# A graph network on one core: SyncE fetches some chunks of two gather passes row by row

## The chip, the cores and the metric

The kernel runs on one core of a Trainium2 chip. The metric is the device time of one execution in microseconds (us). Engines are named as in the profile: PE is TensorE (PEld its weight loads), DVE is VectorE, ACT is ScalarE, POOL is GpSimd and SP is SyncE. SyncE computes nothing; it waits for semaphores, sets others and issues DMAs.

## The reference, cut to what matters

There are 12,500 nodes with 128 features each and 400,000 edges, sorted by dst. Both layers normalise, gather one row of 128 floats for every edge and add rows up by node:

```python
h = relu(layernorm(x))
for _ in range(2):                         # passes one and two
    msgs = h[src] * norm[:, None]
    h = segment_sum(msgs, dst, N); acc += h
x = x + (h0 + acc) / 3
h = relu(layernorm(x))                     # second layer, pass three
msgs = (h @ W[edge_type])[dst] * norm_w    # a table of 16 typed rows for each node
h = segment_sum(msgs, src, N)              # then a layer norm, bias, x @ w_self, residual
```

Passes one and two each fetch 400,000 rows of 512 B from a table of 12,500 rows in device memory, in the order of the edges, and sum them by dst. Pass three does the like with the edges sorted by src inside the kernel, from a table of typed rows.

## The kernel before

**Tiles.** The edges are cut into 3125 chunks of 128 (CHUNKS). Four chunks are a super-chunk (SUP = 4); there are 782 in a pass (SC). GpSimd gathers each chunk with one indirect DMA (L644): 128 rows of the pass's table go to the 128 partitions of one of the 32 slots (SLOTS) of a ring in SBUF (rings, ring3). So the ring holds eight super-chunks. src_t holds the node numbers of the rows, one column for a chunk.

**Summing.** For a step, DVE makes four one-hot tiles that say which edge belongs to which node of a block of 128 nodes, PE multiplies them with the four slots of a super-chunk (super_step, L791), and DVE adds the result to the block's sum (y_step, L1470). A super-chunk that holds the edges of more than one block has more than one step: SUP_STEPS is SC + 97.

**The order of the work around the ring.** Three queues follow each other by semaphores:

- GpSimd issues the gathers of a pass in a row. Ahead of the first chunk of a super-chunk it waits for slot_free, that is, until the super-chunk eight earlier has been used up (L643). A gather adds 16 to rows_gathered of its pair of slots when its data has landed.
- SyncE runs relay_supers (L528 to L540). For super-chunk k it waits until its four gathers have landed (L533) and adds 1 to landed (L534). Then it waits until PE has done the last step of super-chunk k - 1 (L539; the step's number comes from words that are loaded into registers, eight at a time, once in sixteen super-chunks, through several_words, L379), and adds 1 to slot_free (L540).
- PE waits for landed and for the one-hots before a step.

SyncE does these things in order, one after the other. In pass two the sort for pass three is under way on DVE, PE and ACT.

**Other users of SyncE.** Before pass one it loads the inputs (L492 to L515) and two small tables of words (L518, L520). In pass three it runs relay, which also fetches 544 chunks of 128 rows that had been stored early (L559, 64 KB each) and residual rows (L563).

The arrays dimensioned by landing_of and filled (L424 to L437) count what rows_gathered must reach for each super-chunk.

Of the kernel before, what the change touches and what calls it, by code (L numbers as in the profile page):

```python
# [27 lines left out]
I32 = mybir.dt.int32  # L28
# [7 lines left out]
def after(engine, sem, value):  # L36

    if not isinstance(value, int) or value > 0:
        engine.wait_ge(sem, value)
# [46 lines left out]
def build(nc, x, src, dst, etype, ew, weight, alpha, bias, w_self, gamma, beta, out):  # L86
    P = 128
    N, D = x.shape
# [15 lines left out]
    SUP = 4  # L104
    SC = -(-CHUNKS // SUP)
# [19 lines left out]
    SLOTS = 32  # L125
# [17 lines left out]
    BATCH = 8  # L143
    EARLY = list(range(SLOTS + 4, SLOTS + 4 + 3 * 544, 3))
    FETCH_LEAD = 12
    BATCHES = len(EARLY) // BATCH
    STAGES = SLOTS // BATCH
    assert E % P == 0 and D == P and 0 < REST < P and GROUPS * GB == N_BLOCKS
# [2 lines left out]
    assert HALF_SRC % GW == 0 and GC % 4 == 0 and CHUNKS > SLOTS > BEHIND  # L151
    assert len(EARLY) == BATCHES * BATCH and BATCHES > STAGES and ORDER[:2] == [0, 1] and FULL > 2

# [51 lines left out]
    with c:  # L205
        def sb(name, shape, dt=F32):
            return c.enter_context(nc.sbuf_tensor(name, shape, dt))

        def sem(name):
            return c.enter_context(nc.semaphore(name))  # L210

        def several(name, n):
            return [sem(f"{name}_{k}") for k in range(n)]

        def two(name):
            return several(name, 2)

        def dram(name, shape, dt=F32):
            return nc.dram_tensor(name, shape, dt, kind="Internal").ap()

        def sems(names):
# [3 lines left out]
        tabs_d = [dram("gather_table_0", (N_PAD, D)), dram("gather_table_1", (N_PAD, D))]  # L225
# [10 lines left out]
        ring3 = rings[:, :].rearrange("p (s f) -> p s f", f=HW)  # L236
# [43 lines left out]
        reach, sel = sb("reach", [P, P]), sb("sel", [P, 2, P])  # L280
        rest_back = sb("rest_back", [P, SUP])
        spare = work[0:1, 6860:6860 + P]
        words = [sb("words_0", [1, SPANS * P // 2], U16),
                 sb("words_1", [1, (FULL * G_SPANS + L_SPANS) * P // 2], U16)]
        ends = [sb("ends_0", [1, SPANS * P // 2], U16), sb("ends_1", [1, NATW // 2], U16)]
# [14 lines left out]
        below = [work[:, 5120 + k * P:5120 + k * P + EXTRA] for k in range(SORT)]  # L300
# [67 lines left out]
        typed_stored, sums_stored = several("typed_stored", 3), several("sums_stored", 3)  # L368
        y_zeroed, ones_set, blocks_stored, piece_ready = sems("y_zeroed ones_set blocks_stored piece_ready")
        early_stored = several("early_stored", STAGES)  # L370

        s_loaded, out_stored = sem("s_loaded"), sem("out_stored")
        scaled_rows, out_by_dve = sems("scaled_rows out_by_dve")
# [47 lines left out]
        def group(g):  # L421
            return len(pieces[g]), (GC if g < FULL else LC), (GS if g < FULL else LS), g * GC, g * GS

        early_at = {n: r for r, n in enumerate(EARLY)}  # L424
        at_piece = {g: (sum(LC if h == FULL else GC for h in ORDER[:k]), sum(LS if h == FULL else GS for h in ORDER[:k]))
                    for k, g in enumerate(ORDER)}

        filled, landing_of, staging_of = [0] * (SLOTS // 2), [{}, {}, {}], {}
        for p in range(3):
            if p == 2:  # L430
                for r in range(len(EARLY)):
                    filled[r % SLOTS // 2] += 16
                    staging_of[r] = filled[r % SLOTS // 2]
            for n in range(CHUNKS):
                if p < 2:
                    filled[n % SLOTS // SUP * SUP // 2] += 16
                    landing_of[p][n // SUP] = filled[n % SLOTS // SUP * SUP // 2]  # L437
                elif n not in early_at:
                    filled[n % SLOTS // 2] += 16
                    landing_of[p][n // 2] = filled[n % SLOTS // 2]  # L440
# [46 lines left out]
        def _(sp):  # L487
# [40 lines left out]
            def relay_supers(p):  # L528

                for k in range(CREDIT // 16):  # L530
                    sp.sem_inc(landed[p], 16)
                for k in range(SC):
                    sp.wait_ge(rows_gathered[k % SUP_SLOTS * SUP // 2], landing_of[p][k])  # L533
                    sp.sem_inc(landed[p], 1)  # L534
                    m = k - SUP_BEHIND
                    if 0 <= m < SC - SUP_SLOTS:
                        if m % HELD == 0:
                            held = several_words(mybir.EngineType.SP, ends[0], m // HELD)
                        sp.wait_ge(step_summed[p], field(held, m) + (m + 1))  # L539
                        sp.sem_inc(slot_free[p], 1)  # L540

            def relay(p):

# [3 lines left out]
                for n in range(CHUNKS + BEHIND):  # L547
                    if n < CHUNKS and n % 2 == 0:
# [7 lines left out]
                        sp.sem_inc(landed[p], len(pair))  # L556
                    if p == 2 and n + FETCH_LEAD in early_at:
                        r, slot = early_at[n + FETCH_LEAD], (n + FETCH_LEAD) % SLOTS
                        sp.dma_start(ring3[:, slot, 0:D], early_d[r * P:(r + 1) * P, :]) \  # L559
# [30 lines left out]

            for k in range(BATCHES):
                h = k % STAGES * BATCH
# [4 lines left out]
            for k in range(STAGES):  # L597
                sp.wait_ge(early_stored[k], 16 * ((BATCHES - k + STAGES - 1) // STAGES))
            sp.wait_ge(row_loaded, 48)
# [11 lines left out]
        @block.gpsimd  # L611
        def _(pool):
            def rows_at(ap):
                return bass.IndirectOffsetOnAxis(ap=ap, axis=0)

            dst_rows = dst.rearrange("(c e) -> c e", e=P)
            pool.iota(iota_i, pattern=[[1, P]], base=0, channel_multiplier=0).then_inc(iotas_made, 1)
            pool.iota(part_i[:, :], pattern=[[0, 1]], base=0, channel_multiplier=1).then_inc(iotas_made, 1)
            pool.iota(node_i, pattern=[[P, N_BLOCKS]], base=0, channel_multiplier=1).then_inc(iotas_made, 1)
            pool.memset(zero[:, :], 0.0).then_inc(zero_made, 1)  # L620
            pool.memset(ring3[:, :, D:HW], 1.0).then_inc(ones_set, 1)
            need = [pool.value_load(dst[(g + 1) * GC * P - 1:(g + 1) * GC * P].unsqueeze(0), min_val=0, max_val=N - 1)
                    for g in range(piece_of(EARLY[-1]) + 1)]


            pool.wait_ge(chunk_ready, 1)
            for g in range(GROUPS):
                h = g % 3
                after(pool, rows_counted, g - 2)
                for b in range(GB):  # L630
                    pool.indirect_dma_start(drow[:, h, b, :], None, dst_rows,  # L631
                                            rows_at(chunk_u[:, g * GB + b:g * GB + b + 1])) \
                        .then_inc(dst_rows_loaded[h], 16)

            for p in range(2):
                for k in range(RING):
                    pool.wait_ge(table_stored[k], 32 * (p + 1))
                if p == 0:
                    pool.wait_ge(edges_copied, -(-NATC // 4))
                for n in range(CHUNKS):  # L640
                    at = natural_column(n)
                    if n % SUP == 0:
                        after(pool, slot_free[p], n // SUP - SUP_SLOTS + 1)  # L643
                    pool.indirect_dma_start(ring3[:, n % SLOTS, 0:D], None, tabs_d[p], rows_at(src_t[:, at:at + 1])) \  # L644
                        .then_inc(rows_gathered[n % SLOTS // SUP * SUP // 2], 16)


            for r, n in enumerate(EARLY):
                k, g = r // BATCH, piece_of(n)
                if r == 0 or piece_of(EARLY[r - 1]) != g:  # L650
                    pool.wait_ge(blocks_stored, (need[g] >> 7) + 1)
                    pool.sem_inc(piece_ready, 1)
                if r < SLOTS:
                    last = SC - 1 - (SC - 1 - r // SUP) % SUP_SLOTS
                    pool.wait_ge(step_summed[1], last + EXTRA + 1)
                elif r % BATCH == 0:
                    pool.wait_ge(early_stored[k % STAGES], 16 * (k // STAGES))
                pool.indirect_dma_start(ring3[:, r % SLOTS, 0:D].bitcast(I32), None, typed_d,  # L658
                                        rows_at(idx_s[:, column(n):column(n) + 1])) \
                    .then_inc(rows_gathered[r % SLOTS // 2], 16)  # L660
            for n in range(CHUNKS):
                if n < SLOTS and n % BATCH == 0:
                    k = n // BATCH
                    pool.wait_ge(early_stored[k], 16 * ((BATCHES - k + STAGES - 1) // STAGES))
                if n == SLOTS:
                    pool.wait_ge(blocks_stored, N_BLOCKS)
                if n in early_at:
                    continue
                after(pool, slot_free[2], n - SLOTS + 1)
                pool.indirect_dma_start(ring3[:, n % SLOTS, 0:D].bitcast(I32), None, typed_d,  # L670
                                        rows_at(idx_s[:, column(n):column(n) + 1])) \
                    .then_inc(rows_gathered[n % SLOTS // 2], 16)
# [996 lines left out]
```

## Time and profile before

| | |
|---|---|
| Time, median of 3 runs | 11946.05 us (11945.16 to 11946.56) |
| The profiled execution | 11945.95 us |
| its span, first to last instruction | 11944.1 us |
| Busy: PE, DVE, ACT, POOL | 50%, 52%, 9%, 75% |
| DMA moved | 861.82 MB, mean 72 GB/s |
| Share of 16 DMA engines: GpSimd's queue, SyncE's, ScalarE's | 20.1%, 3.1%, 2.9% |
| Passes one and two: first to last gather at L644 | 170.2 to 7995.4 us |

The span is cut into stages by lines: L644 is passes one and two, L658 and L670 are pass three. A duration in the profile is that of the instruction; "issue" as a reason for idle time means that the engine waited for nothing that the profile shows. For SyncE the profile shows the time that an issuing instruction takes on the queue, not the transfer; the time to landing is listed apart.

### The profile page before, as it was taken

The numbers are of one execution on the slowest core, as the hardware profiler recorded it, in microseconds if no ns is written. First come the engines' busy times: TensorE is split into PE (matmuls) and PEld (weight loads), VectorE is DVE, ScalarE is ACT, GpSimd is POOL, SyncE is SP. The second block draws the span as 40 slices with busy tenths as digits, with TensorE's granted clock in tenths as the row PEclk, the third lists the DMA queues.
The fourth block names the chain that finished last, engine by engine and source line by source line (L and its number), as shares of the span: only waits on it lengthen the run. The fifth ranks groups of instructions, "written<-read, shape, count | busy, mean of one in ns | idle before, by whom it ended". The sixth has DMA issues, their size and how long they took to land.

```text
span 11944.1 us, 120239 instructions
## 1 busy us (share of the span) xinstructions
PE 6027.7 (50%) x24339; PEld 5029.5 (42%) x24339; DVE 6172.3 (52%) x23041; ACT 1042.3 (9%) x2772; POOL 8992.4 (75%) x9482
## 2 busy tenths in 40 slices
PE   2444444444444444444455444468166666555655
PEld 2333344444444433334444444444055555444543
DVE  5555555555656555555433222234067776555656
ACT  2011111111111111111000000014000000000001
POOL 6777777777777777777777777777777777777777
PEclk8555555555655555555555555569566666555655
DMA  4222222222222222222222222239532332222222
GB/s 131 53 53 53 53 53 53 53 53 53 53 53 62 65 53 53 53 53 53 53 53 53 58 53 53 58 122 375 154 101 79 79 80 73 53 53 53 53 53 69
DMA packets 574249, 861.82 MB, mean 72 GB/s; under 512 B 164986, under 2 KB 406390, under 8 KB 561030
## 3 DMA queue, kind: packets, MB, share of 16 engines
q0 software_dynamic: 303136, 621.43, 20.1%
q1 hardware_dynamic: 208902, 106.10, 3.1%
q10 hardware_dynamic: 61536, 126.61, 2.9%
q8 instruction: 263, 4.31, 0.1%
q14 instruction: 412, 3.38, 0.1%
HBM read 682.97 MB, written 170.50 MB: 71 GB/s over the span
## 4 chain that ended last, share of the span: by engine, by line
POOL 69%; issue 23%; DMA 6%; PE 1%; SPq 1%; DVE 0%; ACT 0%; DVEq 0%; POOLq 0%; ACTq 0%
POOL rings L644 49%; POOL rings L670 16%; DMA rings<-typed_rows,base 3%; DMA typed_rows<-work 2%; POOL rings L658 2%; SPq L379 1%; POOL walk L631 1%; DMA typed_rows<-base 1%; PE bank L806 1%; PE bank L854 0%; SPq L559 0%; DVE base L1632 0%; DVE O L1569 0%; PE bank L791 0%; DMA tabs<-in_dst 0%
## 5 line engine op out<-in xcount | busy, mean ns | idle before, releaser
L644 POOL DMA_INDIRECT rings<-gather_table,walk x6250 | 5910.9, 946 | 1928.4 <-issue 1904.0
L791 PE MATMUL bank<-rings,O 128*128 x14064 | 3381.7, 420 | 4113.2 <-SPq L534 4066.4
L791 PEld LDWEIGHTS bank<-rings,O 128*128 128x128 f32 x14064 | 2951.4, 312 | 4557.0 <-issue 4556.7
L670 POOL DMA_INDIRECT rings<-typed_rows,base x2581 | 2459.9, 953 | 786.5 <-issue 735.7
L806 PE MATMUL bank<-rings,O 128*128 x7608 | 1979.2, 427 | 1544.8 <-SPq L556 1363.8
L1470 DVE TENSOR_TENSOR base<-base,bank 128x128 f32 x1758 | 505.9, 288 | 3978.2 <-PE bank L791 3961.6
L806 PEld LDWEIGHTS bank<-rings,O 128*128 128x128 f32 x7608 | 1633.3, 305 | 1890.6 <-issue 1882.7
L1632 DVE TENSOR_TENSOR base<-base,bank 128x129 f32 x3804 | 1100.6, 289 | 1476.8 <-PE bank L806 1463.3
L1460 DVE TENSOR_SCALAR O<-iota_f,walk 128x128 f32<-128x128 f32 x7032 | 1644.3, 311 | 0.1
L1569 DVE TENSOR_SCALAR O<-iota_f,tabs 128x128 f32<-128x128 f32 x3804 | 1407.1, 372 | 2.3
L969 ACT COPY bank<-base 128x256 f32<-128x256 f32 (+1 forms) x921 | 333.6, 362 | 4453.9 <-DVE base L1329 3849.9
L658 POOL DMA_INDIRECT rings<-typed_rows,base x544 | 514.1, 945 | 165.8 <-issue 165.2
L1329 DVE COPY_PREDICATED base<-bank,held 128x256 f32<-128x256 int32 (+1 forms) x921 | 463.2, 503 | 23.9
L1326 DVE COPY_PREDICATED base<-bank,base 128x256 f32<-128x256 int32 (+1 forms) x921 | 455.2, 494 | 0.2
L1319 DVE TENSOR_TENSOR bank<-base,bank 128x256 f32<-128x256 f32 (+1 forms) x921 | 397.0, 431 | 3.7 <-ACT held L970 3.7
L854 PE MATMUL bank<-work,held 128*128 128x512 f32 x784 | 364.6, 606 | 33.4 <-ACT work L1053 21.4
L1323 DVE TENSOR_TENSOR base<-base,bank 128x256 f32<-128x256 f32 (+1 forms) x921 | 356.3, 387 | 0.3
L970 ACT COPY held<-base 128x256 f32<-128x256 f32 (+1 forms) x921 | 356.4, 387 | 0.0
L1321 DVE TENSOR_TENSOR base<-base,bank 128x256 f32<-128x256 f32 (+1 forms) x921 | 355.6, 386 | 0.6
L900 ACT ACTIVATE base<-base 128x7 f32<-128x7 f32 x14 | 2.8, 197 | 3428.4 <-DVEq L1587 3428.4
L854 PEld LDWEIGHTS bank<-work,held 128*128 128x128 f32 x784 | 142.8, 194 | 178.7 <-issue 167.8
L727 PE MATMUL bank<-ident,base 128*128 128x128 f32 x892 | 189.9, 364 | 50.4 <-ACT base L954 50.4
(192 smaller groups left out, 1825.2 us busy)
## 6 DMA issues: line engine op xcount, KB each, us to landing
rings<-gather_table,walk POOLq DMA_INDIRECT x6250
typed_rows<-work ACTq DMA_DIRECT2D x66, 1024.0 KB, 8.0
rings<-typed_rows,base POOLq DMA_INDIRECT x3125, 2.6
early_rows<-rings SPq DMA_DIRECT2D x68, 512.0 KB, 7.1
rings<-early_rows SPq DMA_DIRECT2D x544, 64.0 KB
typed_rows<-base ACTq DMA_DIRECT2D x32, 1024.0 KB, 8.0
gather_table<-work SPq DMA_DIRECT2D x15, 448.0 KB, 4.7
residual<-work SPq DMA_DIRECT2D x14, 448.0 KB, 3.5
```

Of the source, the lines that this page charges most:

```text
L644: pool.indirect_dma_start(ring3[:, n % SLOTS, 0:D], None, tabs_d[p], rows_at(src_t[:, at:at + 1])) \
L658: pool.indirect_dma_start(ring3[:, r % SLOTS, 0:D].bitcast(I32), None, typed_d, rows_at(idx_s[:, column(n):column(n) + 1])) \
L670: pool.indirect_dma_start(ring3[:, n % SLOTS, 0:D].bitcast(I32), None, typed_d, rows_at(idx_s[:, column(n):column(n) + 1])) \
L791: mm = pe.matmul(to[:, 0:D], O[:, s % LEAD * SUP + q, :], rings[:, q * HW:][:, bass.ds(slot * (SUP * HW), D)], start=q == 0, stop=q == SUP ...
L806: pe.matmul(to[:, 0:width], O[:, o, :], rings[:, bass.ds(slot * HW, width)], start=True, stop=True).then_inc(step_summed[p], 1)
L854: pe.matmul(bank[2 + q][:, :], h_tr[:, b % 2, :], wmat[:, q * QT:(q + 1) * QT, :].rearrange("p t f -> p (t f)"), start=True, stop=True).th ...
L1326: dve.copy_predicated(wa, mask.bitcast(I32), wb).then_inc(masked, 1)
L1329: dve.copy_predicated(wb, mask.bitcast(I32), like(held[:, m % 2, :], p, d)).then_inc(tasks_done, 1)
L1460: one = dve.tensor_scalar(O[:, v % (LEAD * SUP), :], iota_f[:, :], rel_t[:, at:at + 1], None, ALU.is_equal)
L1470: dve.tensor_tensor(y, y, of[:, 0:D], ALU.add).wait_op(step_summed[p], s + 1, "sem-ge") \
L1569: dve.tensor_scalar(O[:, s % UNROLL, :], iota_f[:, :], rel_s[:, n:n + 1], w_s[:, n:n + 1], ALU.is_equal, ALU.mult).then_inc(onehot_ready[2 ...
L1632: dve.tensor_tensor(y, y, bank[s % UNROLL][:, 0:HW], ALU.add) \
```

## The change

In passes one and two the last chunk of some super-chunks is left out by GpSimd (the continue ahead of L644) and fetched by SyncE. The super-chunks are those of by_rows: 24, 40, ... 776, which are 48 in a pass. For each, SyncE

- loads its 128 node numbers from src into row_words, one partition, half a period ahead (words_for),
- in sixteen iterations of the relay (k = 1 to 768 over all of them) issues eight DMAs each, one row of 512 B from the table at a node number that is held in a register, into one partition of rows_buf. Every second iteration loads sixteen node numbers from row_words into registers,
- two iterations after the last of them waits for all 128 rows and copies rows_buf (128 rows, 64 KB) by one DMA into the slot of the ring, six super-chunks ahead of its use,
- waits for that copy (rows_copied) before it counts the super-chunk as landed.

All of this stands in relay_supers, in order with what it did before; the row issues come after slot_free of the same iteration.

```diff
+    ROWS_EACH = 8
+    ROW_PERIOD = P // ROWS_EACH
+    ROW_LEAD = 6
+    by_rows = list(range(ROW_PERIOD + 8, SC - 1, ROW_PERIOD))
+    ROW_SEMS = 12
...
+        rows_buf = sb("rows_buf", [P, 2, P])
+        row_words = sb("row_words", [1, 2 * P], I32)
...
+        row_chunk = {SUP * k + SUP - 1: j for j, k in enumerate(by_rows)}
...
             for n in range(CHUNKS):
+                if p < 2 and n in row_chunk:
+                    continue
                 if p < 2:
                     filled[n % SLOTS // SUP * SUP // 2] += 16
...
+                def words_for(j):
+
+                    u = p * len(by_rows) + j
+                    chunk = SUP * by_rows[j] + SUP - 1
+                    sp.dma_start(row_words[0:1, u % 2 * P:(u % 2 + 1) * P],
+                                 src[chunk * P:(chunk + 1) * P].unsqueeze(0)).then_inc(words_in[u % 2], 16)
+
+                words_for(0)
                 for k in range(SC):
                     sp.wait_ge(rows_gathered[k % SUP_SLOTS * SUP // 2], landing_of[p][k])
+                    if k in by_rows:
+                        u = p * len(by_rows) + by_rows.index(k)
+                        sp.wait_ge(rows_copied[u % 2], 16 * (u // 2 + 1))
                     sp.sem_inc(landed[p], 1)
...
                         sp.sem_inc(slot_free[p], 1)
+                    if k + ROW_LEAD in by_rows:
+                        u = p * len(by_rows) + by_rows.index(k + ROW_LEAD)
+                        sp.wait_ge(rows_in[u % ROW_SEMS], 16 * P * (u // ROW_SEMS + 1))
+                        sp.dma_start(ring3[:, (SUP * (k + ROW_LEAD) + SUP - 1) % SLOTS, 0:D], rows_buf[:, u % 2, :]) \
+                            .then_inc(rows_copied[u % 2], 16)
+                    j, part = divmod(k - 1, ROW_PERIOD)
+                    if 0 <= j < len(by_rows):
+                        u = p * len(by_rows) + j
+                        if part == 0:
+                            sp.wait_ge(words_in[u % 2], 16 * (u // 2 + 1))
+                            after(sp, rows_copied[u % 2], 16 * (u // 2))
+                        if part == ROW_PERIOD // 2 and j + 1 < len(by_rows):
+                            words_for(j + 1)
+                        first = part * ROWS_EACH
+                        if first % 16 == 0:
+                            node = nc.values_load_multi_w_load_instructions(
+                                row_words[0:1, u % 2 * P + first:u % 2 * P + first + 16],
+                                engines=(mybir.EngineType.SP,), min_val=0, max_val=N - 1,
+                                skip_runtime_bounds_check_because="source nodes are numbered below N")[1]
+                        for r in range(first, first + ROWS_EACH):
+                            sp.dma_start(rows_buf[r:r + 1, u % 2, :], tabs_d[p][bass.ds(node[r % 16], 1), :]) \
+                                .then_inc(rows_in[u % ROW_SEMS], 16)
...
                         after(pool, slot_free[p], n // SUP - SUP_SLOTS + 1)
+                    if n in row_chunk:
+                        continue
                     pool.indirect_dma_start(ring3[:, n % SLOTS, 0:D], None, tabs_d[p], rows_at(src_t[:, at:at + 1])) \
                         .then_inc(rows_gathered[n % SLOTS // SUP * SUP // 2], 16)
```

## Rows read from the trace of the kernel before

**Rows 1.** The page, chain that ended last: shares of the span by engine, then by line.
```profile
POOL 69%; issue 23%; DMA 6%; PE 1%; SPq 1%; DVE 0%; ACT 0%; DVEq 0%; POOLq 0%; ACTq 0%
POOL rings L644 49%; POOL rings L670 16%; DMA rings<-typed_rows,base 3%; DMA typed_rows<-work 2%; POOL rings L658 2%; SPq L379 1%; POOL walk L631 1%; DMA typed_rows<-base 1%; PE bank L806 1%; PE bank L854 0%; SPq L559 0%; DVE base L1632 0%; DVE O L1569 0%; PE bank L791 0%; DMA tabs<-in_dst 0%
```

**Rows 2.** The page, groups: busy, mean ns of one, then idle before them.
```profile
L644 POOL DMA_INDIRECT rings<-gather_table,walk x6250 | 5910.9, 946 | 1928.4 <-issue 1904.0
L670 POOL DMA_INDIRECT rings<-typed_rows,base x2581 | 2459.9, 953 | 786.5 <-issue 735.7
```

**Rows 3.** Waits of POOL, 200 to 7900 us: total, times, longest.
```profile
POOL rings L644 <- issue: 1873.6, 6148, 0.3
POOL rings L644 <- DMA gather_table<-work: 11.2, 1, 11.2
```

**Rows 4.** Waits of SP's queue, whole span: total, times, longest.
```profile
SPq L534 <- DMA rings<-gather_table,walk: 7304.1, 1564, 8.1
SPq L540 <- PE bank L791: 4.6, 5, 2.9
```

**Rows 5.** SyncE's relay lines: ns min/median/max, first and last start; who waited.
```profile
L534 SPq EVENT_SEMAPHORE  x1564: 17/17/17, 180.7 to 7997.9; - x196
  PE bank L791: 4069.8, 1493
...
L379 SPq TENSOR_LOAD <-ends x292: 1648/1653/2783, 183.9 to 11861.8; - x146
...
L539 SPq FUSED_REGOPS  x1548: 62/64/93, 185.8 to 7966.6; - x194
```

**Rows 6.** SyncE's DMA issues by line: ns min/median/max; two with time to landing.
```profile
L492 SPq DMA_DIRECT2D work<-in_edge_type x1: 252/252/252, 169.4 to 169.4; - x1
L492 SPq DMA_DIRECT2D work<-in_edge_weight x1: 391/391/391, 170.1 to 170.1; - x1
...
L520 SPq DMA_DIRECT2D ends<-work x1: 594/594/594, 23.6 to 23.6; - x1
...
L518 SPq DMA_DIRECT2D ends<-work x1: 827/827/827, 22.7 to 22.7; - x1
...
L559 SPq DMA_DIRECT2D rings<-early_rows x544: 319/320/568, 8710.4 to 10077.2; - x182
...
L513 SPq DMA_DIRECT2D base<-in_L_gnn_w_self x1: 435/435/435, 16.5 to 16.5; - x1
DMA to landing us min/median/max: 4.0/4.0/4.0
...
L515 SPq DMA_DIRECT2D rows<-in_L_gnn_ln_beta x1: 432/432/432, 17.4 to 17.4; - x1
DMA to landing us min/median/max: 4.9/5.9/6.1
```

**Rows 7.** Timeline, 16.4 to 18.5 us: start, duration, engine, line.
```profile
16.97 0.44 SPq L515 DMA_DIRECT2D rows<-in_L_gnn_ln_gamma  x1
...
17.45 0.43 SPq L515 DMA_DIRECT2D rows<-in_L_gnn_ln_beta  x1
...
17.92 0.43 SPq L515 DMA_DIRECT2D rows<-in_L_gnn_bias  x1
```

**Rows 8.** TensorE's matmul line of passes one and two: its register operations.
```profile
L791 PEldq FUSED_REGOPS  x7032: 46/46/112, 180.7 to 7998.4; - x196
```

**Rows 9.** GpSimd's loads of one word (L622): ns min/median/max.
```profile
L622 POOLq TENSOR_LOAD <-in_dst x4: 671/782/2797, 2.0 to 15.6; - x4
```

**Rows 10.** The page, DMA issues: median us to landing at the end.
```profile
rings<-typed_rows,base POOLq DMA_INDIRECT x3125, 2.6
```

## What I expect, before the result

> **What bounds the kernel now.** I read the chain of waits first: GpSimd holds 69% of the span and "issue" another 23%, and the largest line is L644, the gathers of passes one and two [rows 1]. The groups of instructions give the price: 6250 gathers at L644, 5910.9 us busy and 1928.4 us idle before them, of which 1904.0 is "issue", so GpSimd waits for nobody [rows 2]. One gather costs (5910.9 + 1928.4) / 6250 = 1.254 us, a super-chunk of four 5.017 us. GpSimd's own waits over most of both passes name SyncE nowhere: slot_free is always there in time [rows 3]. Last I read SyncE, because the change loads that queue. Its wait for a super-chunk's gathers adds up to 7304.1 us in 1564 waits, 4.670 us each [rows 4]. So of every 5.017 us SyncE works 0.347 us and idles the rest. That idle time is what the change spends. TensorE in turn waits for SyncE's landing count, 4069.8 us in 1493 times [rows 5], so work put on SyncE stands between a landing and its matmuls.
>
> **What it removes.** by_rows runs from 24 to 776 in steps of 16: 48 super-chunks a pass, 96 in all (the change's words say 94). 96 x 1.254 = 120.4 us leave GpSimd's stream. If nothing else ends later, the profiled execution of 11945.95 us becomes 11825.5 us. The median shown, 11946.05, is the same within 0.1 us, so no correction is needed. GpSimd's mean pace becomes 120.4 / 1536 = 0.078 us shorter per super-chunk, 4.939 us; this is SyncE's budget in each of the 2 x 768 iterations (k = 1 to 768) that fetch rows.
>
> **What it adds to SyncE**, per iteration:
>
> The relay of before: 0.347 us, which holds one load of eight words in sixteen iterations.
>
> Eight transfers of one row. Each has the issue itself, at least one register operation to make an address from the node number, and the gaps behind both. The trace shows no transfer of one row from a register's address. From below, the shortest issue on SyncE is 0.252 us (53 rows, L492). From above stands 0.594 us (16 elements in one partition, L520, nearest in shape), with 0.827 beyond it (L518). In between are L559, 0.320 us, and at the start of the kernel L513 and L515, 0.432 to 0.437 us [rows 6]. I take 0.320: L559 is the nearest in direction (device memory to SBUF), in the engine and in place (inside a relay loop), and its 544 issues are the steady ones. Note what that row says: 0.320 us is the price of 128 rows together, and nothing makes me expect one row to be much cheaper, since the shortest of all has 53. The gap is 0.045 us: L515's issues start 0.475 us apart and last 0.43 [rows 7]. The register operation is 0.064 us by L539, the same engine [rows 5]; TensorE's, one for each matmul with a moving address, is 0.046 [rows 8]. So a row costs 0.320 + 0.045 + 0.064 + 0.045 = 0.474 us, eight 3.79 us.
>
> The node numbers. Every second iteration loads sixteen words. A load of eight takes SyncE 1.653 us [rows 5]; sixteen are 3.31 us if the price goes by words. From below, GpSimd's one-word load at 0.671 us [rows 9] and SyncE's eight give 0.140 us a word and 2.78 us for sixteen. I take 3.31, as eight words at 1.653 are 0.207 a word and the fixed part of another engine is the weaker row: 1.65 us per iteration (1.39 from below). The Trainium skill ("Runtime: NRT & Kernel Launch", section on instruction fetch mechanics) puts a TENSOR_LOAD at about 200 ns a register even in bulk; by that sixteen would be an estimated 3.2 us, and the row of eight agrees at 0.207 us each.
>
> Once in sixteen iterations, the ring copy (0.320) and the fetch of the node numbers (0.435): 0.047 us.
>
> The sum is 0.347 + 3.79 + 1.65 + 0.047 = 5.84 us against a budget of 4.939. SyncE would no longer hide. Everything in a relay iteration is in order: behind a load or a row issue stand the next super-chunk's landing count, for which TensorE waits, and slot_free, for which GpSimd waits. The ring's eight super-chunks absorb a late burst, not a lasting deficit: once GpSimd's lead is used up, it runs at SyncE's 5.84 us. The deficit is (5.84 - 4.939) x 1536 = 1384 us, and 11825.5 + 1384 = 13,210 us. Pass three and the stretches between passes are not touched.
>
> **What I cost at nothing.** The wait for the 128 rows stands two iterations (some 10 us) behind the last issue; the shown landings of small loads are 4.0 to 6.1 us, and a gather's median is 2.6 [rows 6, 10]. If that cover went, each of 96 waits would cost the excess, at 2 us some 190 us. The ring copy has six iterations. The words come half a period ahead. The traffic on the DMA engines is small: 96 x 128 rows of 512 B are 6 MB beside 861.82. GpSimd's gathers beside SyncE's transfers in pass three take 953 against 946 ns [rows 2]; 7 ns on 6154 gathers is 43 us, which counts only while GpSimd is the bound.
>
> **Rivals.**
> Rival one, other side: SyncE keeps up, and the time is 11,826 us (to 11,869 with the 43 us). It decides at a row cost of (4.939 - 0.347 - 0.047 - 1.65) / 8 = 0.362 us, or 0.394 with the load from below. For it: the load on DMA engines is light, SyncE idles 93% of both passes, and one row has fewer descriptors than any row of the table. Against: even 0.252 + 0.045 + 0.064 + 0.045 = 0.406 us is above both points. The Trainium skill ("DMA: Bandwidth & Descriptors", section "Issuing engines are not separate DMA queues") holds that starting DMAs on several engines saves just the sequencer's issue time, usually small beside the transfer. By that the issues hide and this rival's 11,826 would follow; the rows speak against it here, as 128 rows' issues have to fit under GpSimd's one.
> Rival two, break-even: the cheapest of all rows together, 0.347 + 8 x 0.406 + 1.39 + 0.047 = 5.03 us, gives 11825.5 + 0.093 x 1536 = 11,968 us, 0.2% above the time before.
> Rival three, a dear issue: L520's 0.594 in place of 0.320 makes the iteration 8.03 us and the time 11825.5 + 3.09 x 1536 = 16,570 us. For it: the nearest shape, with one partition on either side. Against: it stands once, right behind another transfer's 0.827 at the kernel's start, where L513 and L515 too are dearer than L559. L515's 0.435 gives 6.76 us and 14,620 us.
>
> **How the numbers follow.** Likeliest, 0.62: SyncE is the bound with an iteration of 5.1 to 7.0 us, 12,070 to 15,000 us, by the nearest row 13,210. Rival three or beyond (over 7.0 us): 0.16. Rival one: 0.17. Rival two, within 0.2%: 0.05. The range of 8 in 10 runs from rival one's 11,820 to 15,000, leaving out the 0.16 above. Within 0.2% (24 us) I call no change, about what a measurement here can tell. Faster 0.17, same 0.05, slower 0.78.
>
> **What the profile after would show.** L644 falls to 6154 gathers at about 946 ns, right in any case. If the sum is right, GpSimd's idle time before them is put down to SyncE or grows by some 1380 us, SyncE's wait at L534's successor nearly vanishes, the chain is held by SyncE's queue, each row's issue lasts about 0.32 us and the loads of sixteen words 3.3 us. The prediction is wrong if SyncE still waits for gathers by about 0.3 us or more an iteration: then the time is near 11,826. A row issue over 0.47 us, or more than one register operation for each, makes it too low. A long wait at the rows' semaphores would mean late landings, a cost that I set to nothing.

## The result, and the profile after

The changed kernel takes 11834.49 us (median of 4 runs, 11832.72 to 11835.91) against 11945.6 us before: a ratio of 0.9907, with a 95% interval of 0.989 to 0.9924. It is faster by 111 us, where I had forecast slower by 1264. Rival one came true: SyncE keeps up.

The chain that ended last and the largest group, on the page of the changed kernel (L691 is L644 of before):

```profile
POOL 71%; issue 24%; DMA 3%; SPq 1%; DVE 1%; PE 1%; DVEq 0%; ACT 0%; POOLq 0%
...
L691 POOL DMA_INDIRECT rings<-gather_table,walk x6154 | 5828.2, 947 | 1900.8 <-issue 1876.9
```

GpSimd still holds the chain, and none of its idle time is put down to SyncE. Busy and idle time of its gathers come to 7729.0 us, against 7839.3 of before [rows 2]. That is 110.3 us of the 113.2 by which the two profiled executions differ (11945.95 and 11832.72). A gather now costs 7729.0 / 6154 = 1.256 us instead of 1.254.

SyncE's wait for gathers in the changed kernel (total, times, longest):

```profile
SPq L557 <- DMA rings<-gather_table,walk: 1011.5, 981, 6.3
```

It was 7304.1 us [rows 4]. The queue is nearly full, but it still waits. Taken at 4.67 us each, as before, the 28 iterations of both passes that fetch no rows keep some 131 us of it, so 880 us are left for the 1536 that fetch: 0.573 us each. GpSimd's pace is 1.256 x 3.9375 = 4.945 us, and SyncE's iteration therefore 4.37 us, not 5.84. That SyncE would still wait 0.3 us or more an iteration was the sign that I had named for being wrong.

What it is made of, by SyncE's new lines in the changed kernel (ns min/median/max, first and last start): L584 issues the rows, L579 loads sixteen node numbers, L548 fetches them, L567 copies into the ring.

```profile
L584 SPq FUSED_REGOPS  x12288: 37/37/47, 185.8 to 7829.1; - x199
L584 SPq MOVE rows_buf<-gather_table x12288: 29/29/38, 185.9 to 7829.1; - x199
L584 SPq DMA_DIRECT2D rows_buf<-gather_table x12288: 224/225/991, 186.0 to 7829.2; - x199
...
L579 SPq TENSOR_LOAD <-row_words x768: 971/1137/2662, 184.8 to 7821.1; - x192
...
L548 SPq DMA_DIRECT2D row_words<-in_src x96: 230/231/2275, 170.5 to 7712.2; - x96
...
L567 SPq DMA_DIRECT2D rings<-rows_buf x96: 477/477/542, 267.4 to 7836.2; - x96
```

A row is two register operations (one more than I counted, both shorter) and an issue of 0.225 us; in the trace rows follow each other at 0.408 us (median). Sixteen node numbers cost 1.137 us, where I had 3.31.

### The profile page after: what moved, and what is told of

Same layout as the page of the kernel before. It is cut to its first block, busy times and chain, and to the rows that moved or that the text cites. A ratio compares the mean times of both kernels' runs of the same rounds, so it can differ in the third digit from the quotient of the medians.

```text
span 11830.9 us, 158063 instructions
## 1 busy us (share of the span) xinstructions
PE 6043.2 (51%) x24339; PEld 5043.0 (43%) x24339; DVE 6170.5 (52%) x23041; ACT 1043.4 (9%) x2772; POOL 8906.7 (75%) x9386
## 4 chain that ended last, share of the span: by engine, by line
POOL 71%; issue 24%; DMA 3%; SPq 1%; DVE 1%; PE 1%; DVEq 0%; ACT 0%; POOLq 0%
POOL rings L691 49%; POOL rings L717 16%; POOL rings L705 4%; DMA rings<-typed_rows,base 3%; SPq L388 1%; POOL walk L676 1%; PE bank L853 0%; DVE base L1679 0%; SPq L604 0%; DVE O L1616 0%; DMA tabs<-in_dst 0%; SPq L616 0%; DMA gather_table<-work 0%; PE bank L838 0%; DMA rings<-gather_table,walk 0%
## 5 line engine op out<-in xcount | busy, mean ns | idle before, releaser
L691 POOL DMA_INDIRECT rings<-gather_table,walk x6154 | 5828.2, 947 | 1900.8 <-issue 1876.9
```

## The experiments

My theory after the result, called a budget: an iteration of SyncE is a sum of issue and load times, GpSimd's pace is its budget, and only what exceeds it is paid, 1536 times. The mechanism of the prediction holds then, and its prices were wrong. The rival: SyncE hardly matters, as the ring of eight super-chunks absorbs what it is late.

**prices**: the kernel before, with one operation in SyncE's idle time of thirteen of every sixteen super-chunks; for example

```diff
+                if c == 1:
+                    row_by(p, words_of(16, I32))
...
+                if c == 7:
+                    landing(p, sp.dma_start(tried[0:1, :], tabs_d[0][5:6, :]))
```

> The kernel before, with one operation more in SyncE's idle time of most super-chunks of passes one and two: loads of 1, 8 and 16 words (32 and 16 bits wide), each followed by one row from a register's address, and issues from fixed addresses of 1, 16, 53, 84 and 128 rows, of one row from SBUF and of sixteen 16-bit elements. Both theories: time unchanged, 11,946 us (within 0.2%), as each operation is under 4.67 us of idle time. Theory 'by the word' (the prediction's): a load costs in proportion to its words whatever their width, so sixteen 32-bit words take twice the eight, and eight 16-bit words (1.65 us) cost what eight 32-bit ones cost; it fails to give the changed kernel's 1.137 us for sixteen. Theory 'by the width': a 16-bit word costs about 0.2 us, a 32-bit word about 0.07, so 16, 8 and 1 words of 32 bits take about 1.14, 0.6 and 0.1 to 0.3 us, and 16, 8 and 1 of 16 bits about 3.3, 1.65 and 0.3. On the issues, theory 'by the transfer's shape': the issue of one row is the cheapest (0.225 us), and it grows with what is issued: 16 and 128 rows 0.30 to 0.32, 53 rows 0.25, 84 rows and the sixteen elements 0.5 us or more. Rival: the issue is flat, 0.22 to 0.25 us in a quiet queue for all, and the 0.32 to 0.59 of the kernel before came from transfers queued ahead.

Measured: 11944.11 us in one run, beside 11944.71 for the kernel before, so nothing of it shows. The loads, in the order of 16, 8 and 1 words of 32 bits and then 16, 8 and 1 of 16 bits, are these rows of one line, each from its own window:

```profile
L554 SPq TENSOR_LOAD <-ends x1: 980/980/980, 3062.4 to 3062.4; - x1
...
L554 SPq TENSOR_LOAD <-ends x1: 696/696/696, 3064.9 to 3064.9; - x1
...
L554 SPq TENSOR_LOAD <-ends x1: 447/447/447, 3069.7 to 3069.7; - x1
...
L554 SPq TENSOR_LOAD <-ends x1: 3432/3432/3432, 3074.7 to 3074.7; - x1
...
L554 SPq TENSOR_LOAD <-ends x1: 1827/1827/1827, 3079.7 to 3079.7; - x1
...
L554 SPq TENSOR_LOAD <-ends x1: 420/420/420, 3084.7 to 3084.7; - x1
```

One word costs 0.42 to 0.45 us at either width. Each further 32-bit word adds (980 - 447) / 15 = 36 ns, and each further 16-bit word (3432 - 420) / 15 = 201 ns. "By the word" falls. "By the width" holds for 8 and 16 words of 16 bits; its 0.07 us for a 32-bit word had spread the price of the first word over all. Why the load of sixteen 32-bit words takes 0.98 us here and 1.137 in the changed kernel, no run settles.

The issues: one row at a fixed address, then 16, 53, 84 and 128 rows, one row out of SBUF, and sixteen 16-bit elements.

```profile
L577 SPq DMA_DIRECT2D tried<-gather_table x94: 228/230/241, 290.5 to 7890.6; - x94
...
L579 SPq DMA_DIRECT2D tried<-gather_table x94: 330/334/335, 295.6 to 7896.6; - x94
...
L581 SPq DMA_DIRECT2D tried<-gather_table x94: 230/236/244, 300.6 to 7900.7; - x94
...
L583 SPq DMA_DIRECT2D tried<-gather_table x94: 316/317/317, 305.6 to 7905.7; - x94
...
L585 SPq DMA_DIRECT2D tried<-gather_table x94: 356/359/366, 310.6 to 7910.7; - x94
...
L587 SPq DMA_DIRECT2D tried<-iota_f x94: 528/541/567, 315.6 to 7915.7; - x94
...
L589 SPq DMA_DIRECT2D tried<-iota_f x94: 497/508/517, 320.6 to 7920.6; - x94
```

The issue isn't flat, and it doesn't go by rows either: 53 rows cost what one does (0.236 and 0.230 us), 16 rows cost more (0.334). The 84 rows took 0.317 us, not the 0.5 or more that I expected. L520's 0.594 [rows 6], my upper bound as nearest in shape, is a transfer out of SBUF into one partition, and the two of that kind here cost 0.508 and 0.541; from device memory the same shape costs 0.230.

**dose2** and **dose4**: the changed kernel with two and four rows more per iteration, into a tile that nobody reads.

```diff
+                        for r in range(first, first + 2):          # 4 in dose4
+                            sp.dma_start(again[r:r + 1, u % 2, :], tabs_d[p][bass.ds(node[r % 16], 1), :]) \
+                                .then_inc(rows_in[u % ROW_SEMS], 16)
                         for r in range(first, first + ROWS_EACH):
```

> The changed kernel, in which SyncE fetches two further rows per iteration (into a tile that nobody reads). Theory 'a budget': an iteration of SyncE is 4.37 us in the changed kernel (4.945 less 0.573 us of waiting for gathers), a row 0.407, so the iteration becomes 5.18 us against GpSimd's 4.945; deficit 0.24 x 1536 = 365 us, time about 12,200 us. Rival 'SyncE doesn't matter': the ring of eight super-chunks absorbs it, time 11,834 us.

> The changed kernel, in which SyncE fetches four further rows per iteration. Theory 'a budget': 4.37 + 4 x 0.407 = 6.00 us, deficit 1.055 x 1536 = 1620 us, time about 13,450 us, with SyncE's wait for gathers gone and GpSimd waiting for SyncE. This is nearly the iteration of 5.84 us that the prediction summed, so it shows whether its mechanism would have given 13,210. Rival 'SyncE doesn't matter': 11,834 us.

Measured, one run each: 11933.82 and 12926.52 us (the kernel before took 11944.71 beside them). Both are slower than the changed kernel, by 99 and 1092 us: the rival falls, and the loss sets in between no and two further rows. The size was below my sum, 12,200 and 13,450. The two runs differ by 993 us for two rows an iteration, (12926.52 - 11933.82) / 1536 / 2 = 0.323 us a row and not 0.407. These lines of dose2 show what the further rows are spared: the row loops (L585 the further rows, L588 the old ones) share an address.

```profile
L588 SPq FUSED_REGOPS  x9216: 37/37/37, 187.6 to 7957.1; - x197
...
L585 SPq FUSED_REGOPS  x3072: 37/37/47, 186.0 to 7954.0; - x192
```

The 3072 rows that are fetched twice compute it once: 9216 is 12288 - 3072. With 0.323 us a row, dose2's deficit of 99 / 1536 = 0.065 us puts the iteration without further rows at 4.945 + 0.065 - 0.646 = 4.36 us, which agrees with the 4.37 read from the waits. In dose4 GpSimd waits for SyncE, and SyncE for nearly nothing (GpSimd's waits, then SyncE's):

```profile
POOL rings L695 <- SPq L564: 1400.1, 1074, 3.4
...
SPq L558 <- DMA rings<-gather_table,walk: 51.4, 13, 6.0
```

**load16**: the changed kernel, the node numbers loaded as 16-bit words.

```diff
-                                row_words[0:1, u % 2 * P + first:u % 2 * P + first + 16],
+                                row_words[0:1, :].bitcast(U16).rearrange("o (n h) -> o n h", h=2)[:, u % 2 * P + first:u % 2 * P + first + 16, 0],
```

> The changed kernel, whose node numbers are loaded sixteen at a time as 16-bit words (the low halves) in place of 32-bit ones; all else the same. Theory 'a budget, and the load was the mis-sized term': such a load costs 3.43 us (as the one beside the kernel before) in place of 1.137, the iteration grows by 1.15 to 5.52 us against GpSimd's 4.945, and the time is 11,834 + 0.575 x 1536 = 12,717 us, so with the load at the price of the prediction the change would have been slower. Rival 'the rows were the mis-sized term': the load is off the bound, time near 11,834 us.

Measured: 12716.54 us, slower than before by 6%. (This one run and all those below but period14 were on another chip, where the kernel before took 11964.5 us and the changed one, later, 11853.33; so the exact agreement with the expected time is partly chance: the deficit by that chip's own runs is 863 / 1536 = 0.562 us, not 0.575.) The load's line and what GpSimd waits for:

```profile
L579 SPq TENSOR_LOAD <-row_words x768: 3253/3418/5164, 184.7 to 8725.8; - x192
...
POOL rings L691 <- SPq L563: 1092.6, 825, 4.5
```

With the load near the price of the prediction (3.42 us, there 3.31) and all else as it is, the change loses. The load's price alone turns the sign.

**skip_only** and **fetch_only**: GpSimd leaves the chunks out and nobody fetches them (part of the rows summed are then wrong ones); and SyncE fetches them although GpSimd leaves nothing out.

```diff
 # skip_only: all of SyncE's new work is gone
-                        sp.wait_ge(rows_copied[u % 2], 16 * (u // 2 + 1))
-                words_for(0)
...
 # fetch_only
-                    if n in row_chunk:
-                        continue
-                        sp.dma_start(ring3[:, (SUP * (k + ROW_LEAD) + SUP - 1) % SLOTS, 0:D], rows_buf[:, u % 2, :]) \
+                        sp.dma_start(again[:, u % 2, :], rows_buf[:, u % 2, :]) \
```

> The changed kernel without SyncE's fetches: GpSimd leaves out the 96 chunks and nobody fetches them (their slots hold older rows). Theory 'gathers grow dearer beside SyncE's transfers': GpSimd's gather is back at 946 ns and 1.2543 us, all 120.4 us are saved, the time is 11,825 us, ratio 0.9899. Rival 'the rest was lost between passes': the time stays at 11,834 us, ratio 0.9907.

> The changed kernel in which GpSimd leaves nothing out and SyncE fetches its 96 chunks as well, copying them to a tile that nobody reads. Theory 'gathers grow dearer beside SyncE's transfers': 6250 gathers at 1.2559 in place of 1.2543 us, time about 11,955 us, ratio 1.0008. Rival: 11,945 us, ratio 1.0000.

Measured: ratios of 0.99 (0.9885 to 0.9916) and 1.0008 (0.9999 to 1.0017). In the medians the first is 120.0 us below its 11964.5, the whole of 96 x 1.254, and the second 9.3 above, where the loss of the changed kernel against 120.4 is some 9. That is what dearer gathers beside SyncE's transfers would give. The intervals of the ratios hold both readings, but the changed kernel's own runs on that chip speak for the dearer gathers: 11850.35 to 11857.69 us, against 11843.81 to 11846.70 for skip_only. Their gathers, the changed kernel's (L691) and then skip_only's (L665):

```profile
L691 POOL DMA_INDIRECT rings<-gather_table,walk x6154 | 5846.5, 950 | 1901.5 <-issue 1877.6
...
L665 POOL DMA_INDIRECT rings<-gather_table,walk x6154 | 5833.5, 948 | 1899.9 <-issue 1875.5
```

Busy and idle time of the gathers differ by 14.6 us (7748.0 and 7733.4), the two profiled executions by 10.5 (11854.34 and 11843.81). So the traces put the lost 9 us into the gathers, some 2 ns each, and not between the passes. Which of SyncE's transfers makes them dearer, no run shows.

**period14**: the 128 rows in 14 iterations instead of 16, to use the 0.57 us that are left.

```diff
-    ROW_PERIOD = P // ROWS_EACH
+    ROW_PERIOD = 14
...
+                        for r in range(P * part // ROW_PERIOD, P * (part + 1) // ROW_PERIOD):
+                            if r % 16 == 0:
+                                node = nc.values_load_multi_w_load_instructions(
```

> The 128 rows of a chunk are spread over 14 iterations in place of 16 (9 or 10 rows in each), so 55 chunks a pass, 110 in all, go by SyncE. Theory 'a budget': iteration 4.37 + 1.14 x 0.478 = 4.92 us against GpSimd's 4.934: SyncE just fits, 14 gathers more are saved at 1.256 us, and the time is about 11,817 us, a ratio of 0.989 to before. If SyncE's iteration is 0.05 us more than I reckon, it is the bound and the time is about 11,890 us. Rival 'SyncE doesn't matter': 11,817 us with room to spare, SyncE's waits for gathers still large.

Measured: 11894.63 us, ratio 0.9959 (0.9945 to 0.9972): faster than before, slower than the changed kernel. GpSimd's and SyncE's waits:

```profile
POOL rings L689 <- SPq L562: 116.8, 183, 2.5
...
SPq L556 <- DMA rings<-gather_table,walk: 47.5, 15, 5.7
```

The second case of the expectation: SyncE is over by (11894.63 - 11817) / 1540 = 0.05 us an iteration, and with 14 gathers fewer the kernel takes 60 us more than the changed one. So near the budget, about one row more an iteration costs more than the gathers saved give back.

**bytes12**: makes a row cheaper first. The node numbers of all these chunks are loaded at the start, GpSimd multiplies them by 512 once, the table is addressed by bytes, and the 128 rows go into 12 iterations.

```diff
+            pool.wait_ge(ids_in, 16)
+            pool.tensor_single_scalar(row_at[:, :], row_at[:, :], 512, ALU.mult).then_inc(at_ready, 1)
...
-                            sp.dma_start(rows_buf[r:r + 1, u % 2, :], tabs_d[p][bass.ds(node[r % 16], 1), :]) \
+                            sp.dma_start(rows_buf[r:r + 1, u % 2, :].bitcast(U8), table_bytes(p)[:, bass.ds(node[r % 16], 4 * D)]) \
```

> A version meant to beat both: node numbers are multiplied by 512 once by GpSimd at the start, and the table is addressed by bytes, so that the register operation of each row goes (0.075 us with its gap); with what that frees, the 128 rows are spread over 12 iterations (10 or 11 rows each), 64 chunks a pass, 128 in all. Theory 'a budget': iteration 4.37 - 8 x 0.075 + 2.67 x (0.32 + 0.07) = 4.81 us against 4.92, SyncE fits, and the time is about 11,945 - 128 x 1.254 + 15 for dearer gathers = 11,800 us, ratio 0.988. If the address costs as much as before, the iteration is 5.6 us and the time about 12,850 us.

> The changed kernel beside the version with byte addresses on one chip. Theory 'a budget': ratio 0.9907 to before, as first measured; SyncE waits about 0.6 us per super-chunk for gathers.

> Byte addresses and a period of 12, on the same chip as the changed kernel. Theory 'a budget': 32 gathers fewer than the changed kernel at 1.256 us less some 12 us for dearer gathers, so about 28 us below it, ratio 0.988 to before. Rival 'the gain was the chip's': both kernels within 5 us of each other.

Measured: 11823.42 us, a ratio of 0.9882 (0.9867 to 0.9897), and, beside the changed kernel on one chip, 0.9886 (0.9869 to 0.9902) against 0.9908 (0.9892 to 0.9925). There the medians are 11826.36 us (11823.95 to 11827.41) and 11853.33 us (11850.35 to 11857.69): 27 us between them, 28 expected, and the runs of the two do not overlap. This version beats both kernels. Its row line and SyncE's wait in the first run:

```profile
L592 SPq MOVE rows_buf<-gather_table x16384: 29/29/38, 191.1 to 7816.2; - x200
L592 SPq DMA_DIRECT2D rows_buf<-gather_table x16384: 219/224/1024, 191.2 to 7816.6; - x200
...
SPq L566 <- DMA rings<-gather_table,walk: 261.9, 278, 6.1
```

The FUSED_REGOPS row is gone, rows follow each other at 0.318 us (median) where the changed kernel takes 0.408, and SyncE still waits a little.

## Why the prediction was wrong, step by step

**The bound and what is removed: right.** GpSimd's gathers set the pace, 6154 are left, and their line lost 110.3 us of the reckoned 120.4. The gather's price rose by under 2 ns, inside the 7 that I had allowed.

**The mechanism: right.** SyncE's iteration is to be set against GpSimd's pace, and the excess is paid 1536 times: dose2, dose4, load16 and period14 all lost in this way, and the ring absorbed no lasting deficit.

**The node numbers: the step that failed.** I priced a load of sixteen words at 3.31 us from the row of eight words at 1.653, without asking how wide those words are. They are 16-bit ones (ends is a tile of U16); the change loads 32-bit ones, 1.137 us. That is 0.57 us an iteration in place of 1.65, and these 1.08 us alone made my sum exceed the budget: 5.84 - 1.08 = 4.76 against 4.94. load16 shows it from the other side. My bound from below, 2.78 us, mixed a 32-bit word that GpSimd loads from device memory with the eight 16-bit ones and so was still 2.4 times the true price. The sentence on the Trainium skill ("Runtime: NRT & Kernel Launch", instruction fetch mechanics: about 200 ns a register) was no second support: the Trainium skill means register loads from device memory by it (same page, "Terms"), and the figure fits the 16-bit loads out of SBUF here (201 ns a word) and not the 32-bit ones (36 ns).

**The rows: too dear, by less.** 0.474 us against 0.408. The issue was 0.225 us where I took L559's 0.320, the price of 128 rows. The shortest row that I had, 0.252 us for 53 rows, would have been nearer, and 0.406 us, which I named as the cheapest of all rows together, was nearly exact, in part by luck: it has an issue of 0.252 us with one register operation, where the row has 0.225 and two. Alone this step would not have turned the sign: 0.067 x 8 is 0.53 us, and with the true load 4.37 + 0.53 = 4.90 still fits.

**Rival one** gave 11,826 to 11,869 us; measured were 11,834. I gave it 0.17, because its deciding point, 0.362 us a row, was reckoned with the load at 1.65. With 0.57 it is (4.945 - 0.347 - 0.57 - 0.04) / 8 = 0.50 us, above even the 0.474 that I took for a row. One wrong price had spoilt both my sum and the point at which I judged its rival.

**What I cost at nothing** cost nothing: SyncE's list of waits has none for the rows or for the copy. The copy into the ring takes 0.477 us to issue, not 0.320, and the words 0.231, not 0.435; both stand once in sixteen iterations.

The sum of the new prices is 0.347 + 8 x 0.408 + 0.57 + 0.04 = 4.22 us; 0.15 us of the 4.37 stay unexplained by them. In the trace some 0.06 of it are pauses of about 0.33 us that SyncE makes between two instructions of the row loop every 128 or 256 of its instructions (281 of them, 94 us in all). What they are, I did not try.

## What to carry to other kernels

When an idle queue is given work, price each new instruction by a row with the same width, source and shape, and not by the row with the same name; then set the sum against the pace of the engine it follows. Where such a sum lies near its budget (here 18% above it), the sign can hang on the worst-known price: ask what the time is if that one is a third of what you took. Work may move to an idle queue for the price of its issue, but the gain shrinks again about one row past the budget (period14), so make the item cheaper before adding more (bytes12).

## What the runs showed of the hardware

- A register load from SBUF took SyncE 0.45, 0.70 and 0.98 us for 1, 8 and 16 words of 32 bits (prices; 1.137 for 16 in the changed kernel), but 0.42, 1.83 and 3.43 us for as many of 16 bits.
- The issue of a DMA on SyncE took 0.23 us for 1 and for 53 rows, 0.317 for 84, 0.334 for 16 and 0.359 for 128. The Trainium skill ("DMA: Bandwidth & Descriptors", section on why a DMA increments its semaphore by 16) says that a transfer runs on the largest number of engines up to 16 that divides, on both of its sides, the slowest dimension larger than 1. In the trace these five issues have 1, 53, 84, 16 and 128 pieces of 512 B; by the rule that would be 1, 1, 14, 16 and 16 engines. The measured prices are in that order and not in the order of the rows; on which engines the pieces ran, no trace here shows.
- One row of 512 B out of SBUF into one partition is issued as sixteen pieces of 32 B, and the issue takes 0.541 us; from device memory it is one piece and takes 0.230 (prices).
